# Causal attention on eight cores: the mask only on the diagonal blocks, and the scores in products of 128 columns

## The chip, the cores and the metric

The kernel runs on the 8 cores of one Trainium2 chip. Each core takes 16 of the 128 images and does the same program on them; there is no exchange between cores. The metric is the device time of the slowest core in microseconds, as the median of several executions.

## What is computed

A vision tower: a tokenizer makes 256 tokens of 64 channels from each image, a linear attention follows, then a block of causal attention and a mixture of 8 experts. The change is in the causal attention, with 4 query heads of 16 channels and 2 key heads:

```python
scores = jnp.einsum('bhtd,bhsd->bhts', q, k) / jnp.sqrt(jnp.float32(HD))
causal = jnp.tril(jnp.ones((Tx, Tx), dtype=bool))
scores = jnp.where(causal[None, None], scores, jnp.float32(-1e+30))
att = jax.nn.softmax(scores, axis=-1)
y = jnp.einsum('bhts,bhsd->bhtd', att, v).transpose(0, 2, 1, 3).reshape(Bx, Tx, Cx)
```

Here Tx is 256, so an image and a head have scores of 256 x 256: two blocks of 128 queries by two blocks of 128 keys. The first query block sees only the first key block, through the triangle. The second query block sees the first key block in full and the second through the triangle.

## The kernel before

Four stages share the program: a (tokenizer), b (linear attention), c (causal attention) and d (experts). The stages are generators on every engine, and a list written out by hand (`second_schedule`) says which stage issues its next slot; every engine then works its queue in that order. Stage c fills most of the time from about 265 to 400 us, d begins at about 400 us.

Stage c works on GROUPS = 4 groups t of four images (two pairs of two). A group has 12 slots n, one unit of scores in each: `part, head = divmod(n, 4)`.

- In part 0 (n = 0 to 3) a unit holds the scores of one head for the first query block of all four images, against the first key block: four blocks of 128 columns side by side, 512 columns in all.
- In parts 1 and 2 (n = 4 to 7 and 8 to 11) a unit holds the second query block of the two images of one pair, each against both key blocks: 2 x 256 columns.

A unit is built in one PSUM bank of 128 x 512 float32 (`pS`, three banks in turn). First TensorE multiplies a bf16 identity with a bf16 mask of 512 columns (line 1525), which puts 0 or -1e30 into the bank; then the products of the rotated queries (`QH`, stationary) and keys (`KR`, moving) are added onto it, with start=False: four of 128 columns in part 0 (line 1532), two of 256 columns in parts 1 and 2 (line 1537). The operands are float32, and each such product is recorded as two passes, each with its own weight load. The last product raises scores_ready. The mask has two forms, `mask_b[:, 0]` with a triangle in each of the four blocks, and `mask_b[:, 1]` with zeros and a triangle by turns: [zero, triangle, zero, triangle].

What follows a unit: VectorE takes the negated maximum of each row (`maxima`, line 1757), ScalarE the exponentials with their sums (line 1436), VectorE the reciprocals (line 1764), GpSimd divides (line 1323). Three slots later TensorE transposes the result (line 1551), and ScalarE (even n, line 1444) or VectorE (odd n, line 1770) copies it out of PSUM. TensorE may begin unit n only when the exponentials of unit n - 3 are done, because the bank is then free.

In the same slots lies other work for the groups before and after: projections of queries and keys for t + 1 (lines 1605 and 1610), their rotation on VectorE (lines 1791 and 1814), values (line 1573), the output projection (line 1649), statistics of t + 2 (lines 1722 to 1749), and the router of t - 2 (lines 1825 to 1892). For VectorE most of this stands in slots n = 4 to 11.

Of the kernel before, what the change touches and what calls it, by code (L numbers as in the profile page):

```python
# [1207 lines left out]
def causal_attention_phase(nc, functions, ctx, sem, banks, wpack, cpack, H2, before, flat_loaded):  # L1208


    def sb(name, shape, dt=F32):
        return ctx.enter_context(nc.sbuf_tensor("c_" + name, shape, dt))
# [12 lines left out]
    ident_b = sb("ident_b", [128, 128], BF16)  # L1225
    mask_b = sb("mask_b", [128, 2, 512], BF16)
# [35 lines left out]
    pS = [banks[0], banks[1], banks[5]]  # L1262
# [14 lines left out]
    def wait(eng, name, value):  # L1277

        if value > 0:
            eng.wait_ge(S[name], value)  # L1280
# [229 lines left out]
    def tensor(pe):  # L1510
        pe.wait_ge(S["consts_loaded"], 64)

        def scores(t, u, n):

            part, head = divmod(n, 4)
            if t == 0 and n == 0:
                pe.wait_ge(S["prep_act"], 7)
                pe.wait_ge(before["ht_ready"], GROUPS)
                pe.wait_ge(before["hsq_ready"], GROUPS)
                pe.wait_ge(before["qkv_ready"], 4 * GROUPS)  # L1520
                pe.wait_ge(before["second_scaled"], 4 * GROUPS)
            if n == 0:
                pe.wait_ge(S["kr_ready"], 2 * t + 2)
            wait(pe, "exp_ready", 12 * t + (n - 2))
            nc.tensor.matmul(pS[n % 3][:], ident_b[:], mask_b[:, min(part, 1), :], start=True, stop=False)
            if part == 0:
                pe.wait_ge(heads_loaded[head], 16 * (t + 1))
            q, k = QH[head], KR[u % 2]
            if part == 0:
                for m in range(4):  # L1530
                    o = 256 * (m // 2)
                    last = nc.tensor.matmul(pS[n % 3][:, 128 * m:128 * m + 128], q[:, m % 2, o:o + 128], k[m % 2][:, o:o + 128],
                                            start=False, stop=(m == 3))
            else:
                o = 256 * (part - 1)
                for i in range(2):
                    last = nc.tensor.matmul(pS[n % 3][:, 256 * i:256 * i + 256], q[:, i, o + 128:o + 256], k[i][:, o:o + 256],  # L1537
                                            start=False, stop=(i == 1))
            last.then_inc(S["scores_ready"], 1)

        def transpose_probs(t, n):
# [133 lines left out]
        def step(t, u):  # L1675
            for n in range(12):
                if has(t):
                    scores(t, u, n)
# [36 lines left out]
    def vector(dve):  # L1715
# [239 lines left out]
        for t in range(-2, GROUPS + 3):  # L1955
            yield from step(t, t % 4)

    return Stage(sync, gpsimd, scalar, tensor, vector, signals=S, tiles={"flat": FT, "residual": RES, "gate_rows": GT_ROWS, "ident": c("ident", 128)})


# [554 lines left out]
```

## Time and profile before

| | before |
|---|---|
| time, median of 3 runs | 559.57 us (558.8 to 560.59) |
| profiled execution | 560.53 us, span 558.7 us on core 3 |
| spans of the cores | 553.4 to 558.7 us |
| TensorE matmul busy | 475.4 us, 85% of the span |
| TensorE weight loads busy | 283.9 us, 51% |
| VectorE busy | 384.3 us, 69% |
| ScalarE busy | 294.2 us, 53% |
| GpSimd busy | 275.6 us, 49% |

The profile is of one execution, read on its slowest core. Matmuls are pipelined: a record lasts from the start of one to its modelled end, and neighbours overlap, so what one costs in a dense stretch is the distance from its start to the next start. The granted clock is given as a share of the full 2.4 GHz; 0.5 is 1.2 GHz.

### The profile page before, as it was taken

The page shows a single profiled execution, that of the slowest core. Times are in us where ns is not written, and L with a number is a line of the kernel's source. Part 1 is how long each engine was busy: PE and PEld are TensorE (multiplying, and loading weights), DVE is VectorE, ACT ScalarE, POOL GpSimd, SP SyncE. Part 2 cuts the span into 40 slices and gives each one's busy share as a digit, 9 for nine tenths or more (in the row PEclk, how much of TensorE's full clock was granted, in tenths as well). Part 3 has the DMA queues.
Part 4 walks back from the last instruction along what each step waited for, and adds up shares of the span by engine and source line. Part 5 has one row for each costly group of instructions (what it writes and reads, how often), then busy time and mean ns, then how long its engine had stood idle before and what let it go on. Part 6 is the DMA issues. An engine that isn't in the chain of part 4 may idle for free. (4 is left out here: it accounts for less than half of the span.)

```text
span 558.7 us, 11269 instructions; the slowest of 8 cores (553.4 to 558.7 us)
## 1 busy us (share of the span) xinstructions
PE 475.4 (85%) x4076; PEld 283.9 (51%) x4076; DVE 384.3 (69%) x728; ACT 294.2 (53%) x692; POOL 275.6 (49%) x255
## 2 busy tenths in 40 slices
PE   1789999999989677865997999998758889999997
PEld 1344555555444335643866778776423334444443
DVE  2555899999999695887487595976455575545453
ACT  3366666756643434742467576586634434444342
POOL 0047677568221223783345364656454464666551
PEclk9999999999999795857699999999876999999999
DMA  8980042140000002001201011039200627767600
GB/s 226 337 279 2 2 152 80 74 152 1 3 1 2 1 2 82 11 0 39 77 19 22 2 39 39 23 69 202 42 0 0 126 44 134 145 152 144 125 19 21
DMA packets 17943, 40.39 MB, mean 72 GB/s; under 512 B 6880, under 2 KB 7136, under 8 KB 16864
## 3 DMA queue, kind: packets, MB, share of 16 engines
q1 hardware_dynamic: 17888, 39.67, 28.1%
q8 instruction: 33, 0.54, 0.4%
q14 instruction: 22, 0.18, 0.1%
HBM read 34.29 MB, written 1.18 MB: 63 GB/s over the span
## 5 line engine op out<-in xcount | busy, mean ns | idle before, releaser
L2165 PE MATMUL bank<-h,d_wsb 64*128 64x512 f32 x176 | 91.6, 646 | 14.5 <-DVE d_hidden L2223 10.7
L2122 ACT ACTIVATE d_silu<-bank 128x512 f32<-128x512 f32 x88 | 52.3, 597 | 79.5 <-PE bank L2166 70.8
L1323 POOL TENSOR_TENSOR c_pr<-c_pr,c_rsum 128x512 f32<-128x512 f32 x48 | 50.3, 1049 | 61.3 <-DVE c_rsum L1764 61.0
L1436 ACT ACTIVATE c_pr<-bank,c_mx 128x128 f32<-128x128 f32 (+1 forms) x128 | 52.5, 428 | 44.5 <-DVE c_mx L1757 44.4
L2166 PE MATMUL bank<-d_gate_slots,d_wsb 64*128 64x512 f32 x128 | 67.4, 647 | 0.0
L2223 DVE TENSOR_TENSOR d_more_hidden<-d_silu,bank 128x512 f32<-128x512 f32 x56 | 38.2, 685 | 35.7 <-ACT d_silu L2122 35.3
L407 ACT ACTIVATE a_wbc<-bank 128x512 f32<-128x512 f32 x64 | 34.7, 594 | 40.6 <-PE bank L576 40.6
L2165 PEld LDWEIGHTS bank<-h,d_wsb 64*128 64x128 f32 x176 | 30.5, 195 | 49.2 <-DVE d_hidden L2223 20.6
L650 DVE TENSOR_TENSOR a_prod<-bank,a_q 128x512 f32<-128x512 f32 x64 | 43.8, 685 | 13.9 <-PE bank L554 13.3
L1757 DVE TENSOR_REDUCE c_mx<-bank 128x2 f32<-128x512 f32 (+1 forms) x48 | 32.5, 681 | 22.7 <-PE bank L1537 14.2
L2100 POOL TENSOR_TENSOR d_gate_slots<-h,d_gate_slots 128x512 f32<-128x512 f32 x32 | 40.9, 1290 | 10.9 <-DMA d_gate_slots<-gate_lines 10.9
L658 DVE TENSOR_TENSOR a_vw<-bank,a_wbc 128x512 f32<-128x512 f32 x64 | 43.3, 676 | 3.4 <-PE bank L558 2.5
L2223 DVE TENSOR_TENSOR d_hidden<-d_silu,bank 128x512 f32<-128x512 f32 x32 | 21.9, 686 | 31.7 <-ACT d_silu L2122 31.7
L666 DVE TENSOR_REDUCE a_ag<-a_vw 128x32 f32<-128x512 f32 x64 | 43.2, 676 | 0.0
L2091 POOL TENSOR_TENSOR d_more_hidden<-d_more_hidden,d_gate_slots 128x512 f32<-128x512 f32 x18 | 22.7, 1275 | 41.0 <-DVE d_more_hidden L2223 40.9
L576 PE MATMUL bank<-a_wt,a_csb 64*64 64x512 f32 x256 | 42.4, 600 | 0.0
L1551 PE MATMUL bank<-c_csb,c_pr 128*128 128x128 f32 x192 | 30.2, 281 | 9.8 <-ACT c_pts L1444 4.6
L558 PE MATMUL bank<-a_x,a_w_value 64*64 64x256 f32 x256 | 33.6, 390 | 1.4 <-DVE a_vw L658 1.4
L554 PE MATMUL bank<-a_x,a_w_key 64*64 64x256 f32 x256 | 32.1, 379 | 2.7 <-DVE a_vw L658 2.7
L1537 PE MATMUL bank<-c_kr,c_qh 128*128 128x256 f32 x128 | 32.8, 379 | 0.0
L558 PE MATMUL bank<-a_early,a_w_value 64*64 64x256 f32 x256 | 32.6, 382 | 0.0
L273 POOL TENSOR_TENSOR a_ls<-a_lg,a_mx 128x512 f32<-128x512 f32 x8 | 8.5, 1058 | 48.8 <-DVE a_mx L682 48.8
(240 smaller groups left out, 1175.8 us busy)
## 6 DMA issues: line engine op xcount, KB each, us to landing
a_x<-in_x SPq DMA_DIRECT2D x4, 2048.0 KB, 13.2
d_gate_slots<-gate_lines SPq DMA_DIRECT2D x16, 512.0 KB, 8.9
a_early<-in_x SPq DMA_DIRECT2D x3, 2048.0 KB, 27.7
d_gate_slots<-gate_lines SPq DMA_DIRECT2D x16, 252.0 KB
a_early<-in_x SPq DMA_DIRECT2D x4, 512.0 KB, 10.4
c_qh<-c_qc SPq DMA_DIRECT2D x16, 128.0 KB, 2.3
h<-c_ft SPq DMA_DIRECT2D x16, 128.0 KB, 2.7
d_gate_slots<-gate_lines SPq DMA_DIRECT2D x8, 168.0 KB
```

Of the source, the lines that this page charges most:

```text
L558: last_v = nc.tensor.matmul(pV[j % 2][out_rows, o], w_value[rows, out_rows], patch_row(X[tv % BUFFERS][rows], 2 * g + r), start=True, stop ...
L576: last = nc.tensor.matmul(dst[out_rows, :], csb[rows, a:a + 64], WT[t % 2][rows, :], start=True, stop=True)
L650: nc.vector.tensor_tensor(by_patch(products_of(CHUNKS * t + p)), by_patch(pK[p % 2][:]), over_pixels(Q[t % 2][:, 32 * p:32 * p + 32]), ALU ...
L658: nc.vector.tensor_tensor(VW[j % 2][:], pV[j % 2][:], WBC[j % 4][:], ALU.mult).then_inc(S["vw_ready"], 1)
L666: nc.vector.tensor_reduce(AG[t % 2][:, 32 * g:32 * g + 32], by_patch(VW[j % 2][:]), AX.X, ALU.add).then_inc(S["ag_ready"], 1)
L1323: nc.gpsimd.tensor_tensor(p, p, each(RSUM[n % 4][:, 0:segments], 512 // segments), ALU.mult).then_inc(S["probs_ready"], 1)
L1436: last = nc.scalar.activation(PR[n % 4][:, o], pS[n % 3][:, o], ACT.Exp, bias=MX[n % 3][:, b:b + 1], accum_out=SUM[n % 4][:, b:b + 1])
L2100: nc.gpsimd.tensor_tensor(gates, F2[u][:], gates, ALU.mult).then_inc(S["xg_ready"], 1)
L2122: nc.scalar.activation(SG[k][:], pH1[own(t, n)][:], ACT.Silu).then_inc(S["silu_ready"], 1)
L2165: nc.tensor.matmul(pH1[own(t, n)][:], wsb[gate_rows, cols], F2[u][gate_rows, :], start=True, stop=True)
L2166: last = nc.tensor.matmul(pH3[third(t, n)][:], wsb[up_rows, cols], gated[up_rows, :], start=True, stop=True)
L2223: nc.vector.tensor_tensor(HG[(UNITS * t + n) % RING][:], SG[g % 2][:], pH3[third(t, n)][:], ALU.mult).then_inc(S["hh_ready"], 1)
```

## The change

In parts 1 and 2 the mask product is issued only for the second key block of each image, the two blocks with a triangle: 256 columns in two runs of 128, read from and written to places 256 columns apart. The zeros for the first key block are no longer added. start=True stands on this product as before. The products of queries and keys are cut at the border between the key blocks: four products of 128 columns, two with the same stationary queries one after the other, instead of two of 256. Part 0 is left as it is.

```diff
+        def diagonal(ap):
+
+            return ap.rearrange("p (i k c) -> p i k c", i=2, k=2)[:, :, 1, :]
+
         def scores(t, u, n):
 
             part, head = divmod(n, 4)
@@
             wait(pe, "exp_ready", 12 * t + (n - 2))
-            nc.tensor.matmul(pS[n % 3][:], ident_b[:], mask_b[:, min(part, 1), :], start=True, stop=False)
+            if part == 0:
+                nc.tensor.matmul(pS[n % 3][:], ident_b[:], mask_b[:, 0, :], start=True, stop=False)
+            else:
+                nc.tensor.matmul(diagonal(pS[n % 3][:]), ident_b[:], diagonal(mask_b[:, 1, :]), start=True, stop=False)
@@
             else:
                 o = 256 * (part - 1)
                 for i in range(2):
-                    last = nc.tensor.matmul(pS[n % 3][:, 256 * i:256 * i + 256], q[:, i, o + 128:o + 256], k[i][:, o:o + 256],
-                                            start=False, stop=(i == 1))
+                    for kb in range(2):
+                        m = 256 * i + 128 * kb
+                        last = nc.tensor.matmul(pS[n % 3][:, m:m + 128], q[:, i, o + 128:o + 256], k[i][:, o + 128 * kb:o + 128 * kb + 128],
+                                                start=False, stop=(i == 1 and kb == 1))
             last.then_inc(S["scores_ready"], 1)
```

## Rows read from the trace of the kernel before

**Rows 1.** Stage windows, core 3: busy of each engine (instructions), clock, DMA.
```profile
278.00:392.00 114.00, 107.51 (x890) 84.19 (x889) 85.38 (x188) 76.79 (x271) 61.89 (x59) 0.99 0.26 57
```
**Rows 2.** Timeline, VectorE, core 3: start, us, instruction, idle before and its releaser.
```profile
281.99 0.69 DVE L1757 TENSOR_REDUCE c_mx<-bank 128x2 f32<-128x512 f32 x1 [1.03 <-PE bank L1537]
...
315.79 0.69 DVE L1757 TENSOR_REDUCE c_mx<-bank 128x2 f32<-128x512 f32 x1 [2.43 <-PE bank L1537]
...
321.05 1.20 DVE L1735 TENSOR_SCALAR c_v<-c_v 128x8 f32<-128x8 f32 x1
...
351.33 0.69 DVE L1757 TENSOR_REDUCE c_mx<-bank 128x2 f32<-128x512 f32 x1 [0.68 <-PE bank L1537]
...
381.40 0.69 DVE L1757 TENSOR_REDUCE c_mx<-bank 128x2 f32<-128x512 f32 x1 [1.34 <-PE bank L1537]
```
**Rows 3.** Windows inside the first three pieces, core 3, columns as in rows 1.
```profile
282.00:297.00 15.00, 14.73 (x102) 10.42 (x101) 14.60 (x33) 10.46 (x31) 6.48 (x7) 1.00 0.14 31
316.00:332.00 16.00, 15.75 (x113) 11.61 (x112) 15.61 (x34) 10.03 (x28) 8.47 (x8) 1.00 0.11 25
352.00:368.00 16.00, 15.30 (x115) 11.31 (x113) 15.58 (x34) 10.44 (x28) 10.82 (x9) 1.00 0.15 34
```
**Rows 4.** Timeline, TensorE, core 3: waits at the ends of pieces one to three.
```profile
295.89 0.63 PE L1551 MATMUL bank<-c_csb,c_pr 128*128 128x128 f32 x4 [0.24 <-DVE c_pts L1770]
...
331.44 0.63 PE L1551 MATMUL bank<-c_csb,c_pr 128*128 128x128 f32 x4 [0.25 <-DVE c_pts L1770]
...
364.17 0.63 PE L1551 MATMUL bank<-c_csb,c_pr 128*128 128x128 f32 x4 [0.70 <-DVE c_pts L1770]
```
**Rows 5.** Timeline, TensorE, core 3: units of part 1 and part 0, narrow products.
```profile
317.76 0.38 PE L1525 MATMUL bank<-c_mask_b,c_ident_b 128*128 128x512 bf16 x1
317.98 1.03 PE L1537 MATMUL bank<-c_kr,c_qh 128*128 128x256 f32 x4
318.84 0.60 PE L1551 MATMUL bank<-c_csb,c_pr 128*128 128x128 f32 x4
...
339.94 1.05 PE L1532 MATMUL bank<-c_kr,c_qh 128*128 128x128 f32 x8
340.83 0.60 PE L1551 MATMUL bank<-c_csb,c_pr 128*128 128x128 f32 x4
341.26 1.00 PE L1605 MATMUL bank<-c_w_in,c_urt 128*128 128x64 f32 x8
342.10 1.08 PE L1610 MATMUL bank<-c_urt,c_w_img 128*128 128x512 f32 x2
343.02 0.38 PE L1525 MATMUL bank<-c_mask_b,c_ident_b 128*128 128x512 bf16 x1
```
**Rows 6.** Single lines, cores 3 and 0: duration ns min/median/max, first and last start.
```profile
L1525 PE MATMUL bank<-c_mask_b,c_ident_b x48: 376/379/634, 264.8 to 391.5; 128*128 128x512 bf16 x48
...
L1537 PEld LDWEIGHTS bank<-c_kr,c_qh x128: 190/190/190, 278.3 to 392.1; 128*128 128x128 f32 x128
...
L1525 PE MATMUL bank<-c_mask_b,c_ident_b x48: 376/379/631, 264.0 to 386.9; 128*128 128x512 bf16 x48
```
**Rows 7.** Cores: span and mean granted clock.
```profile
core 0: 554.2 us, clock 0.941
...
core 3: 558.7 us, clock 0.929
```
**Rows 8.** Timeline and window of core 3, then timeline of core 0, TensorE.
```profile
304.88 1.00 PE L1551 MATMUL bank<-c_csb,c_pr 128*128 128x128 f32 x4 [2.35 <-ACT c_pts L1444]
...
310.95 1.03 PE L1537 MATMUL bank<-c_kr,c_qh 128*128 128x256 f32 x4
...
304.90:308.30 3.40, 3.40 (x16) 3.24 (x17) 1.62 (x4) 3.12 (x17) 1.72 (x2) 0.51 0.01 2
...
301.95 0.63 PE L1551 MATMUL bank<-c_csb,c_pr 128*128 128x128 f32 x4 [2.35 <-ACT c_pts L1444]
...
306.37 0.81 PE L1537 MATMUL bank<-c_kr,c_qh 128*128 128x256 f32 x3
```

## The prediction

> **What bounds the kernel now.** I read the busy time by stage first. The attention stage, from about 278 to 392 us on the slowest core, has TensorE busy for 107.5 of 114 us and VectorE for 85.4 [rows 1]. That looks like a stage that TensorE bounds, in which every nanosecond taken from it would count. The timeline of VectorE says otherwise, and it has to be read next. In each of the four groups t there is a long piece in which VectorE never waits. It begins with the last maximum (line 1757) for which VectorE did wait on TensorE, at 281.99, 315.79, 351.33 and 381.40 us [rows 2], and behind each of these its timeline shows no wait for at least 15, 15, 16 and 6 us. In windows inside the first three pieces VectorE is busy for 14.6 of 15.0, 15.6 of 16.0 and 15.6 of 16.0 us [rows 3]. TensorE is as dense there, but at the end of the second and third piece it is TensorE that waits, 0.25 and 0.70 us, for a copy by VectorE (line 1770) [rows 4]; the first piece ends in the same way, with 0.24 us [rows 4]. So there are two kinds of stretch. Between the start of part 1 (n = 4) and VectorE's last wait on TensorE, TensorE sets the pace. Behind that, VectorE's own queue does, and then, until n = 4 of the next group, the chain of ScalarE's exponentials and VectorE's reciprocals.
>
> The even cores are shorter by about 4 us and behave alike; the time is that of the slowest core, so core 3 is read.
>
> **What the mask and the products cost.** Matmul durations overlap, so I take start to start. With both parts at the full clock, a unit of part 1 or 2 reads: mask at 317.76, products at 317.98, next line at 318.84 [rows 5]. The mask of 512 bf16 columns holds TensorE for 0.22 us. The four passes (two products of float32 operands, recorded as two passes each) hold it for 0.86 us, 0.215 each.
>
> The new form of the products is already in the trace, in part 0: eight passes of 128 columns, each with its own weight load, from 339.94 to 340.83 us, 0.89 us [rows 5]. Thus 0.111 us a pass against 0.215 for a pass twice as wide. A weight load lasts 0.190 us by its record [rows 6], yet passes follow every 0.111 us, so the loads are pipelined and hidden. The split costs 0.89 - 0.86 = +0.03 us per unit. There are four more passes and four more loads per unit, 128 of each in 32 units.
>
> The restricted mask has 256 columns. By proportion it takes 0.11 us instead of 0.22, a gain of 0.11. No record shows a mask of that width or a write in two runs, so I bound it. Below: eight passes of only 64 columns, line 1605, take 0.84 us from 341.26 to 342.10, so 0.105 each [rows 5]; a narrow product does not get below that with a load of float32 weights, and the products behind the mask load such weights. The gain is then at most 0.22 - 0.105 = 0.115. Above: the mask stays at 0.22, the gain is nothing. In the middle a load may stick out: the product at 342.10 holds on to 343.02, 0.92 us, where its two passes of 512 columns are worth four of 256, 0.86 (it follows 64-column passes), so up to 0.06 may be given back. I take 0.11, because part 0 shows 128-column passes hiding just such loads, and bf16 identity weights are no longer to load than now.
>
> Net per unit: -0.11 + 0.03 = **-0.08 us**, with ends of -0.02 (a load sticks out) and -0.085, and +0.03 if the mask gains nothing. For all 8 x 4 = 32 units that is 32 x 0.08 = 2.6 us less of TensorE.
>
> **What of it lies on the path.** Only the units ahead of VectorE's last wait in each group: n = 4 and 5 in the first two groups, n = 4 to 6 in the last two (the waits of [rows 2] are for n = 5, 5, 6 and 6, counted by the maxima in each group). These are 2 + 2 + 3 + 3 = 10 units, 10 x 0.08 = **0.8 us**. In the other 22 units, 1.8 us, TensorE gets ahead of a VectorE that has no gap to close. The cover is VectorE's back-to-back work. What TensorE saves there returns as a longer wait for the copy: 6 x 0.08 = 0.48 us is added in each of the first two groups and 5 x 0.08 = 0.40 in the others, so 0.25 should become about 0.73 and 0.70 about 1.1 [rows 4]. If that cover were not there, these units would bring the 1.8 us as well.
>
> Nothing is moved past another engine's work, and no wait is added. The semaphores stay where they are, and the last product of a unit still carries the increment.
>
> Behind 392 us everything hangs on the attention's end. Core 0 issues its last mask at 386.9 us and core 3 at 391.5 [rows 6], 4.6 us apart, and their spans are 554.2 and 558.7 us [rows 7], 4.5 apart. So a shift at the end of attention arrives almost in full: the rest of the program takes 167.3 us on the one and 167.2 on the other.
>
> **A rule that speaks against the change.** The trace has no matmul whose output is in separate runs; the code's mask and products all write one run. The Trainium skill, PSUM — Partial Sum Buffer, section "Specifications (TRN2)", says that any non-contiguous access pattern slows matmuls significantly, and names no factor; the new mask writes two runs of 128 columns with a gap of 128. By that rule the mask would gain nothing or even cost more; no row here can show it.
>
> **The rivals.**
> 1. TensorE bounds the whole stage after all, because VectorE's chain itself shifts with TensorE (one of its operations, on 8 columns, lasts 1.20 us in the second piece [rows 2]; whatever holds it up may fall better). Then all 32 units count: -2.6 us. The dense TensorE in [rows 1] speaks for it; VectorE's gapless pieces [rows 3] against.
> 2. The mask does not get cheaper, so the change does not do what it says: the unit costs +0.03 us, on 10 units +0.3 us. Were a write in two runs to pass at half the pace, 256 columns would take as long as 512 now, which is this same case. Only at a quarter of the pace, 0.43 us for the mask (+0.24 us a unit), would all 32 units count, since TensorE then falls behind VectorE: 32 x 0.24 = +7.7 us.
> 3. The clock, ending slower. At 304.88 us TensorE of core 3 has waited 2.35 us, and then its granted clock is 0.51 (1.2 GHz) until about 308.3 [rows 8]. From there to the products of n = 4 it takes 310.95 - 304.88 = 6.07 us; core 0, with the same wait but the full clock, takes 306.37 - 301.95 = 4.42 [rows 8]. One fall costs 1.65 us on the path. The longer waits at the ends of the second and third groups could bring such a fall there: it decides from the second of them on (2 x 1.65 - 0.8 = +2.5 us); a single one gives +0.85 and stays within the bound. Against it: waits of 1.1 us are less than half of that 2.35, and core 0 kept its clock even so.
> 4. The same mechanism in the other direction: the fall at 304.9 is gone on all odd cores, 0.8 + 1.65 = -2.45 us.
>
> **How the numbers follow.** The profiled execution took 560.53 us, of which 558.7 are the span; the sum is made on that span, and 0.96 us above the median of the three runs, 559.57. I carry the difference to the median: 559.57 - 0.8 = **558.8 us**. About 0.3%, 1.7 us, is what a measurement of this kernel can tell from no change. Chances: the forecast 0.63; rival 1, at 557.0, 0.14; rival 2 at +0.3 us, 559.9, 0.08, and its dear form at +7.7, 567.3, 0.02; rival 3 with two falls at +2.5, 562.1, 0.07; rival 4, at 557.1, 0.06. The forecast and the cheap form of rival 2 stay within 0.3%, save some 0.01 on the fast side and 0.01 on the slow side for the scatter of medians. So faster 0.21, same 0.69, slower 0.10. The range takes in rivals 1 and 4 below and a single fall of the clock above (559.57 + 0.85 = 560.4): 556.9 to 560.5, and leaves out 0.1 above and a little below. The ends of the unit's cost alone (10 x -0.085 to 10 x 0.03) reach from 558.7 to 559.9.
>
> **What would show it.** Right: masks of parts 1 and 2 followed by their product after 0.11 us; eight passes in 0.89; TensorE's busy time lower by about 2.6 us; waits ahead of line 1551 near 0.7 and 1.1 us at the ends of groups two and three; the last mask some 0.8 us earlier. Wrong: a mask at 0.2 us or more (rival 2); the stage shorter by 2 us or more with waits for line 1770 unchanged (rival 1); a granted clock of about 0.5 in a new place between 308 and 390 us (rival 3), or 1.0 at 305 us on the odd cores (rival 4). The prediction is wrong above all if VectorE's pieces get shorter themselves.

## The result, and the profile after

The changed kernel has a median of 558.8 us against 560.01 us for the kernel before, in runs taken in turn; the ratio is 0.9975 with a 95% interval of 0.9964 to 0.9987, so between 0.7 and 2.0 us less. The profiled execution took 558.22 us, with a span of 556.4 us on core 4. That core is read here against core 3 of before: they are the slowest of their executions, and their clock falls in the same places (more on this below).

The page of the kernel after, busy time (share of the span) and instructions:

```profile
PE 471.3 (85%) x4204; PEld 287.6 (52%) x4204; DVE 384.3 (69%) x728; ACT 294.2 (53%) x692; POOL 275.7 (50%) x255
```

Only TensorE has changed. It has 128 matmuls and 128 weight loads more than before (4204 against 4076), as many as the cut adds in 32 units. VectorE and ScalarE are busy for the same time to 0.1 us. TensorE's busy time is 4.1 us lower than in the profile before; on all cores that share one pattern of the clock (explained below) and over two executions of each kernel the means are 473.5 and 470.7 us, 2.8 us apart, near the 2.6 of the forecast.

The timeline of TensorE, core 4, kernel after, with columns as in [rows 4]. The first four lines answer to [rows 5], the next three to [rows 4], the one at 303.04 to [rows 8]:

```profile
317.20 1.02 PE L1619 MATMUL bank<-c_urt,c_w_img 128*128 128x512 f32 x2
318.06 0.27 PE L1532 MATMUL bank<-c_mask_b,c_ident_b 128*128 128x256 bf16 x1
318.17 1.06 PE L1546 MATMUL bank<-c_kr,c_qh 128*128 128x128 f32 x8
319.07 0.60 PE L1560 MATMUL bank<-c_csb,c_pr 128*128 128x128 f32 x4
...
294.04 0.63 PE L1560 MATMUL bank<-c_csb,c_pr 128*128 128x128 f32 x4 [0.69 <-DVE c_pts L1779]
...
303.04 0.99 PE L1560 MATMUL bank<-c_csb,c_pr 128*128 128x128 f32 x4 [2.35 <-ACT c_pts L1444]
...
329.44 0.63 PE L1560 MATMUL bank<-c_csb,c_pr 128*128 128x128 f32 x4 [0.71 <-DVE c_pts L1779]
...
361.95 0.63 PE L1560 MATMUL bank<-c_csb,c_pr 128*128 128x128 f32 x4 [1.09 <-DVE c_pts L1779]
```

Mask to product is now 318.17 - 318.06 = 0.11 us where it was 0.22, and the eight narrow passes reach to 319.07, 0.90 us where four wide ones took 0.86. A unit takes 1.01 us instead of 1.08. The waits at the ends of the first three pieces are 0.69, 0.71 and 1.09 us instead of 0.24, 0.25 and 0.70: what TensorE saves behind VectorE's last wait comes back there as idle time.

The timeline of VectorE, core 4, kernel after: the maxima that wait for TensorE, from the second one of part 1 in group one on (answers to [rows 2]):

```profile
277.84 0.69 DVE L1766 TENSOR_REDUCE c_mx<-bank 128x2 f32<-128x512 f32 x1 [1.71 <-PE bank L1546]
...
280.14 0.69 DVE L1766 TENSOR_REDUCE c_mx<-bank 128x2 f32<-128x512 f32 x1 [0.95 <-PE bank L1546]
...
313.80 0.69 DVE L1766 TENSOR_REDUCE c_mx<-bank 128x2 f32<-128x512 f32 x1 [2.35 <-PE bank L1546]
...
349.10 0.69 DVE L1766 TENSOR_REDUCE c_mx<-bank 128x2 f32<-128x512 f32 x1 [0.60 <-PE bank L1546]
...
375.79 0.69 DVE L1766 TENSOR_REDUCE c_mx<-bank 128x2 f32<-128x512 f32 x1 [1.24 <-PE bank L1546]
...
379.10 0.69 DVE L1766 TENSOR_REDUCE c_mx<-bank 128x2 f32<-128x512 f32 x1 [1.33 <-PE bank L1546]
```

The line of before that answers to the one at 375.79 (core 3):

```profile
378.09 0.69 DVE L1757 TENSOR_REDUCE c_mx<-bank 128x2 f32<-128x512 f32 x1 [1.32 <-PE bank L1537]
```

The distances between them tell where the gain is. From 280.14 to 313.80 it is 33.66 us, and was 33.80; two units of the path lie between. From 313.80 to 349.10 it is 35.30, was 35.54; three units. From 349.10 to 375.79 it is 26.69, was 26.76; from there to 379.10 it is 3.31, was 3.31. So group four gave 0.07 us where its three units should give 0.23.

Windows of the kernel after, core 4, columns as in [rows 1], for the stage and inside the second piece (answer to [rows 1, 3]):

```profile
278.00:392.00 114.00, 105.21 (x1016) 88.66 (x1014) 86.56 (x191) 78.17 (x273) 62.58 (x59) 0.99 0.27 57
...
314.00:330.00 16.00, 15.29 (x137) 12.43 (x136) 15.61 (x34) 10.11 (x29) 8.48 (x8) 1.00 0.12 28
```

TensorE lost 2.3 us of busy time in the stage. In the second piece VectorE is busy for 15.61 of 16 us as before, with TensorE at 15.29 instead of 15.75.

### The profile page after: what moved, and what is told of

Same layout as the page of the kernel before. It is cut to its first block and busy times, and to the rows that moved or that the text cites. A ratio compares the mean times of both kernels' runs of the same rounds, so it can differ in the third digit from the quotient of the medians.

```text
span 556.4 us, 11525 instructions; the slowest of 8 cores (551.0 to 556.4 us)
## 1 busy us (share of the span) xinstructions
PE 471.3 (85%) x4204; PEld 287.6 (52%) x4204; DVE 384.3 (69%) x728; ACT 294.2 (53%) x692; POOL 275.7 (50%) x255
## 5 line engine op out<-in xcount | busy, mean ns | idle before, releaser
L1546 PEld LDWEIGHTS bank<-c_kr,c_qh 128*128 128x128 f32 x256 | 31.1, 192 | 6.1 <-issue 6.0
L1546 PE MATMUL bank<-c_kr,c_qh 128*128 128x128 f32 x256 | 33.8, 275 | 0.0
```

What stands on the lines that cost most here:

```text
L1546: last = nc.tensor.matmul(pS[n % 3][:, m:m + 128], q[:, i, o + 128:o + 256], k[i][:, o + 128 * kb:o + 128 * kb + 128], start=False, stop=( ...
```

## How the experiments are measured

From one execution to the next, even of the same kernel, the start of the attention moves, by up to 3.8 us on one core (core 5 of the kernel before: 267.1 and 263.3 us). The length of the stretch from the first to the last product of queries and keys holds to 0.3 us on cores with the same pattern of the clock, and the change acts inside it, so I read that stretch on every core, from the first and last starts of its lines. Single lines of TensorE, first those of before (core 3; core 0 goes from 264.4 to 387.8), then of after (core 4):

```profile
L1532 PE MATMUL bank<-c_kr,c_qh x128: 270/275/421, 265.2 to 373.5; 128*128 128x128 f32 x128
...
L1537 PE MATMUL bank<-c_kr,c_qh x128: 379/379/379, 278.5 to 392.3; 128*128 128x256 f32 x128
```

```profile
L1539 PE MATMUL bank<-c_kr,c_qh x128: 270/275/422, 263.7 to 371.3; 128*128 128x128 f32 x128
...
L1546 PE MATMUL bank<-c_kr,c_qh x256: 275/275/275, 276.7 to 390.1; 128*128 128x128 f32 x128
```

That is 392.3 - 265.2 = 127.1 us before and 390.1 - 263.7 = 126.4 after. Core 0 of before has 123.4. The two lengths belong to two patterns of the granted clock, which windows of the kernel before show (core 3, then core 0):

```profile
259.00:275.00 16.00, 11.05 (x53) 9.57 (x53) 7.50 (x17) 6.85 (x25) 4.35 (x4) 0.68 0.01 2
299.00:309.00 10.00, 7.65 (x75) 6.98 (x74) 6.18 (x13) 5.28 (x26) 4.83 (x5) 0.83 0.00 1
```

```profile
259.00:275.00 16.00, 10.63 (x70) 9.13 (x71) 9.35 (x21) 8.29 (x36) 5.26 (x6) 0.89 0.07 18
299.00:309.00 10.00, 7.65 (x79) 6.06 (x77) 6.19 (x14) 7.14 (x36) 5.88 (x6) 1.00 0.01 2
```

Long cores, as I call them, have the clock at 1.2 GHz for longer at the start (0.68 of the window, against 0.89) and once more at about 303 us (0.83 against 1.00); short cores keep 2.4 GHz there. A few cores lie between (core 5 of before, 125.1 us) and are left aside. The slowest core is nearly always a long one. All stretches below are compared within one pattern. Figures for whole runs are ratios to the kernel before, run in turn with it on the same chip.

## The experiments

**The kernel before once more, and the kernel after once more.** No edit.

> The kernel before, unchanged. It tells what of the 1.2 to 1.4 us is chance. In the profile of before the attention's first product began at 264.2 to 267.1 us on the eight cores, in that of the changed kernel at 262.6 to 265.4, 1.6 us earlier on the mean, although nothing ahead of it is changed. If that is chance, this run shows a mean as low as 263.5 in one profile or another, or at least a spread between executions of the order of 1 us, and a ratio of 1.000 within 0.2%. If the changed program somehow starts attention sooner, this run lies at 265 again. Ahead of that the stretch from the first to the last product of the scores should be 126.9 to 127.1 us on cores whose clock falls at 264 for 10 us and again at 304, and 123.4 on cores without these falls.

> The changed kernel, once more. Stretch from first to last product 126.4 us on cores with both falls of the clock, 0.6 us less than before. If the change is worth only that, the ratio is 0.9987; if something else comes on top, it stays at 0.9975 beside a same_again of 1.000.

Before: 1.0015 (1.0002 to 1.0028). After: 0.9993 (0.998 to 1.0006). The unchanged kernel comes out 0.15% apart from itself, so the 0.25% of the first measurement hold scatter, and the second shows 0.1%. The mean start of the attention over the eight cores, 265.0 us in the profile of before and 263.7 in that of after, is 263.9 in this execution of the unchanged kernel: its shift is chance. The stretches are tight: long cores 126.9 to 127.1 us before (five cores) and 126.3 to 126.5 after (five), as in the first pair. The change is worth 0.6 us there, in both executions of each kernel.

**The change only on the units of the path, and only on the others.** The two kernels part the 32 units by the line of the prediction. For the first:

```diff
             if part == 0:
                 nc.tensor.matmul(pS[n % 3][:], ident_b[:], mask_b[:, 0, :], start=True, stop=False)
-            else:
+            elif n <= (5 if t < 2 else 6):
                 nc.tensor.matmul(diagonal(pS[n % 3][:]), ident_b[:], diagonal(mask_b[:, 1, :]), start=True, stop=False)
+            else:
+                nc.tensor.matmul(pS[n % 3][:], ident_b[:], mask_b[:, 1, :], start=True, stop=False)
```

The products follow the same condition; the second kernel has `n > (5 if t < 2 else 6)` instead.

> The changed form only in the 10 units ahead of VectorE's last wait on TensorE in each group (n = 4 and 5 in the first two groups, 4 to 6 in the last two); the other 22 as before. Theory of the prediction, VectorE covers the others: the stretch from first to last product is that of after_again, 126.4 us with both falls, and the waits for the copy at the ends of groups one to three stay at 0.24, 0.25 and 0.70 us. Rival, TensorE bounds all: only 10/32 of the gain, so 0.2 us instead of 0.6. TensorE's busy time falls by 10 x 0.08 = 0.8 us.

> The changed form only in the other 22 units. Theory of the prediction: no gain, the stretch stays at 127.0 us with both falls (123.4 without), and the waits for the copy grow by 6 x 0.08 = 0.46 us to 0.70 in groups one and two and by 5 x 0.08 = 0.4 to 1.1 in group three. Rival: 22/32 of the gain, 0.4 us, and the waits as before.

The timeline of TensorE in the kernel with the other 22 units changed (core 3), and then in the kernel with the 10 units of the path changed (core 3): the ends of the pieces.

```profile
294.25 0.63 PE L1567 MATMUL bank<-c_csb,c_pr 128*128 128x128 f32 x4 [0.70 <-DVE c_pts L1786]
...
329.79 0.63 PE L1567 MATMUL bank<-c_csb,c_pr 128*128 128x128 f32 x4 [0.72 <-DVE c_pts L1786]
...
362.53 0.63 PE L1567 MATMUL bank<-c_csb,c_pr 128*128 128x128 f32 x4 [1.09 <-DVE c_pts L1786]
```

```profile
294.74 0.63 PE L1567 MATMUL bank<-c_csb,c_pr 128*128 128x128 f32 x4 [0.23 <-DVE c_pts L1786]
...
330.13 0.63 PE L1567 MATMUL bank<-c_csb,c_pr 128*128 128x128 f32 x4 [0.26 <-DVE c_pts L1786]
...
362.62 0.63 PE L1567 MATMUL bank<-c_csb,c_pr 128*128 128x128 f32 x4 [0.70 <-DVE c_pts L1786]
```

With only the 22 covered units the waits take on the length of the full change, and the long cores have 126.9 to 127.0 us, as before: nothing gained. With only the 10 units of the path the waits stay as before, and the long cores have 126.3 to 126.5: the whole gain. Short cores say the same: 122.7 to 122.8 with the 10 units changed, 123.4 before, and 123.4 on three of the four short cores with the 22 (the fourth, 124.5, has a fall of the clock at the end of the stretch, of which more below). The ratios, 0.9991 (0.9978 to 1.0003) and 0.9996 (0.9981 to 1.0011), cannot part the two; the stretches and the waits do. So does the span of all eight cores in the mean over the executions that stand in the ratios: 555.1 us before and 555.5 once more, 554.1 with the 10 units, 555.0 with the 22, 553.9 with all 32. (That mean moves by more than 0.6 us because the short cores also take less time behind the stretch: 165.0 us with the 10 units, 166.2 to 166.4 on three of the four short ones before.) Rival 1 falls.

Distances on one short core of each kernel, from the first product to the maxima of VectorE for which it waits, and to the last product:

| us | before, core 0 | after, core 0 | 10 units, core 4 | 22 units, core 4 |
|---|---|---|---|---|
| to n = 5 of group one | 14.67 | 14.52 | 14.49 | 14.68 |
| to n = 5 of group two | 32.14 | 32.01 | 32.00 | 32.15 |
| to n = 6 of group three | 35.54 | 35.31 | 35.30 | 35.54 |
| to n = 6 of group four | 30.08 | 30.00 | 29.98 | 30.08 |
| to the last product | 10.97 | 11.96 | 10.93 | 10.95 |

The first three lines hold to 0.1 us and mostly to 0.02 on all short cores. The 10 units give about 0.15, 0.15, 0.23 and 0.08 us, the 22 nothing.

**The cut without the restricted mask.**

```diff
-            if part == 0:
-                nc.tensor.matmul(pS[n % 3][:], ident_b[:], mask_b[:, 0, :], start=True, stop=False)
-            else:
-                nc.tensor.matmul(diagonal(pS[n % 3][:]), ident_b[:], diagonal(mask_b[:, 1, :]), start=True, stop=False)
+            nc.tensor.matmul(pS[n % 3][:], ident_b[:], mask_b[:, min(part, 1), :], start=True, stop=False)
```

> The full mask of 512 columns as before, only the products in parts 1 and 2 cut into four of 128 columns. A unit should cost 0.22 + 0.89 us from start to start, 0.03 more than before, whatever theory holds. On 8 to 10 units that is 0.2 to 0.3 us more for the stretch from the first to the last mask; the waits for the copy at the ends of groups one to three shrink by up to 6 x 0.03 = 0.2 us, from 0.24, 0.25 and 0.70 to about 0.06, 0.07 and 0.55.

0.9987 (0.9967 to 1.0008). Long cores have 127.2 to 127.4 us and short ones 123.7 to 123.8, so +0.2 to +0.4: the cut costs what the sum gave it, about 0.03 on each unit of the path. The waits for VectorE at the ends of pieces one and two are gone, and the third is 0.57 us. The other half, the restricted mask with products of 256 columns, was not tried.

**No mask product in parts 1 and 2.**

```diff
-            nc.tensor.matmul(pS[n % 3][:], ident_b[:], mask_b[:, min(part, 1), :], start=True, stop=False)
+            if part == 0:
+                nc.tensor.matmul(pS[n % 3][:], ident_b[:], mask_b[:, 0, :], start=True, stop=False)
...
-                                            start=False, stop=(i == 1))
+                                            start=(i == 0), stop=(i == 1))
```

> The kernel before with the mask product left out in parts 1 and 2 (the first product clears the bank instead), so those scores are not masked. This more than doubles the saving per unit, 0.22 us. VectorE theory: 10 units count, 2.2 us less than before, and the waits for the copy grow by 6 x 0.22 = 1.3 us to 1.5 in groups one and two. Rival, TensorE bounds all: 32 x 0.22 = 6.9 us less.

0.9959 (0.994 to 0.9978). The dose is 0.22 us a unit instead of 0.08. Long cores have 125.4 to 125.5 us, 1.6 less, and two short ones 121.5 to 121.6, 1.8 less: divided by 0.22 these are 7 and 8 units (on the long cores the end of the stretch has a new fall of the clock, 0.83 from 386 to 396 us on core 1, which takes a little back). The waits for VectorE's copy grow to 1.26, 1.48 and 1.28 us. At nearly three times the dose the pieces still hide all of what lies behind them; 32 units would have given 7.0 us. That the ratio, 2.3 us, meets the 2.2 expected is in part chance: the long cores have 1.6 of it in the stretch, and take 164.8 to 165.0 us behind it, where the kernel before takes 166.0 to 166.4.

**What is the cover made of? VectorE relieved.** If VectorE alone sets the pace of the pieces, then taking two operations off it, about 1 us each, must shorten them. The sums of the rotated keys for the next group go from VectorE to GpSimd, in the kernel before and in the kernel after.

```diff
+        def rotate_key(t, u, i):
+            pool.wait_ge(S["kc_ready"], 2 * t + (i + 1))
+            pool.wait_ge(S["ks_ready"], 2 * t + (i + 1))
+            wait(pool, "scores_ready", 12 * (t - 1))
+            nc.gpsimd.tensor_tensor(KR[u % 2][i][:], KC[i][:], KS[i][:], ALU.add).then_inc(S["kr_ready"], 1)
...
+                if n in (9, 10) and t >= 0 and has(t + 1):
+                    rotate_key(t + 1, u + 1, n - 9)
...
-                        rotate_key(t + 1, u + 1, 0)
+                        if t < 0:
+                            rotate_key(t + 1, u + 1, 0)
```

> The kernel before, with the sum of the two rotated key halves (line 1814, two operations of 1.0 to 1.1 us in each of three groups on VectorE, in the middle of its gapless piece) given to GpSimd for all groups but the first. VectorE theory: its pieces get shorter by about 2 us in each of groups one to three; TensorE's waits of 0.24, 0.25 and 0.70 us for the copy vanish, and TensorE bounds the pieces: 1.2 us less, if nothing at the start of the next group waits for the keys. Rival, TensorE bounds already: within 0.2 us of before.

> The same move in the changed kernel: the cover is taken away. VectorE theory: the 18 units of groups one to three that lay under VectorE's pieces or ahead of them now all count, as do the waits of 0.69, 0.71 and 1.09 us: 2.5 us less than after_again, and about 2.3 us less than kr_pool_before (24 units x 0.08 and the three of the last group), where the change without the move brought 0.6. Rival, the units never were covered: the difference to kr_pool_before stays 0.6 us.

1.0053 (1.0029 to 1.0076) and 0.9993 (0.9977 to 1.001). It gave nothing: the long core of the first has 127.4 us (0.4 more than before) and short ones 123.7 (0.3 more), the long ones of the second 126.7 to 126.9 (0.3 to 0.4 more than after). So between the two the change is worth 0.6 us of stretch again, where 2.3 were expected. The ratios are 0.6% or 3.4 us apart, and that would mislead: most of it lies behind the stretch, where the two slowest cores of the first kernel take 168.5 and 168.6 us with a granted clock of 0.50 from 404 to 428 us, the long cores of the second 166.3 to 166.4 with 0.64. Why the clock is lower there is open. The timeline of TensorE, first kernel, core 5, shows why the relief gave nothing:

```profile
294.34 0.38 PE L1533 MATMUL bank<-c_mask_b,c_ident_b 128*128 128x512 bf16 x1 [0.46 <-ACT c_pr L1444]
...
330.17 0.39 PE L1533 MATMUL bank<-c_mask_b,c_ident_b 128*128 128x512 bf16 x1 [0.47 <-POOL c_kr L1366]
...
363.03 0.39 PE L1533 MATMUL bank<-c_mask_b,c_ident_b 128*128 128x512 bf16 x1 [0.57 <-POOL c_kr L1366]
```

The wait for VectorE is gone, and at the same place stands a wait for ScalarE's exponentials or for the key sum on its new engine. ScalarE has a stall of its own in the first two pieces; its timeline in the kernel before (core 3) shows the first:

```profile
292.37 1.28 ACT L75 ACT_TABLE_LOAD   x1
293.67 0.21 ACT L1416 ACTIVATE c_rs<-c_rv 128x8 f32<-128x8 f32 x1
293.78 0.28 ACT L1420 ACTIVATE c_sdm<-c_mu,c_eps_rms 128x8 f32<-128x8 f32 x1
294.08 1.28 ACT L75 ACT_TABLE_LOAD   x1
295.38 0.47 ACT L1436 ACTIVATE c_pr<-bank,c_mx 128x256 f32<-128x256 f32 x1
```

Two table loads around two small roots, 3.0 us without an exponential; the next pair starts at 328.00. VectorE is not the only cover: it ends the first piece nearly together with ScalarE, and in the other two GpSimd's sum is as late as VectorE's was.

**VectorE and ScalarE relieved.** As above, and the roots are taken as exp(0.5 ln x), whose two functions share a table with the exponential of the scores.

```diff
-                functions.load(Functions.ROOT)
-                nc.scalar.activation(RS[:], RV[:], ACT.Sqrt).then_inc(S["rs_ready"], 1)
+                root(0, t + 3, RS, RV, "rs_ready")
...
+        def root(k, t, dst, src, done, **how):
+            functions.load(Functions.LOGARITHM_EXPONENTIAL)
+            nc.scalar.activation(LOGS[k][:], src[:], ACT.Ln, **how).then_inc(S[f"log{k}_ready"], 1)
+            act.wait_ge(S[f"log{k}_ready"], t)
+            nc.scalar.activation(dst[:], LOGS[k][:], ACT.Exp, scale=0.5).then_inc(S[done], 1)
```

> kr_pool_before, in which the sum of the key halves stands on GpSimd, and besides ScalarE's square roots as exp(0.5 ln x), from the table that its exponentials use: the two table loads of 1.28 us at slot 8 of each group are gone. In kr_pool_before VectorE was relieved of 2 us a group and nothing came of it; its pieces then ended in waits for ScalarE (1.39, 0.90, 0.97 us) and TensorE waited for the exponentials and for GpSimd's key sum. Theory now: three engines end the piece almost together, VectorE, and just behind it ScalarE with its table loads and GpSimd. Then this kernel, relieved of both, is 1.5 to 3 us faster than before. Rival: VectorE's relief was worth nothing because TensorE holds the pace within the group; then it stays within 0.5 us of kr_pool_before.

> The same in the changed kernel. With the cover really gone, the units behind VectorE's last wait count too: up to 24 units of groups one to three and some of group four, so 1.5 to 2.2 us less than kr_logs_before, where the change alone took 0.6 us off the stretch. If the difference is 0.6 again, the cover is not what these two edits took away.

0.9961 (0.9945 to 0.9976) and 0.9897 (0.9874 to 0.9921); medians 557.4 and 554.15 us. Now the same change is worth 3.2 us in the whole run. With VectorE alone relieved the whole runs differed by as much, so it is again the stretch that has to tell. In the kernel before, so relieved, TensorE no longer waits at the ends of the first two pieces; the first wait there is that at the end of the third, 0.57 us for GpSimd's key sum at 362.67 (core 1). The stretch shows how much comes from more units counting: cores with the fall of the clock at 303 us have 122.8 to 123.2 us without the change and 121.7 with it, 1.3 us in the mean; those without the fall 122.7 (one core) and 120.5 to 121.1, so 1.6 to 2.2. At least half of the 2.5 us that TensorE saves arrives, instead of a quarter, and instead of the 0.6 with VectorE alone relieved. The rest of the 3.2 us goes with the clock as far as one execution of each shows: the fall at about 303 us is on seven of eight cores without the change and on two of eight with it. That the change took it away is not shown. Windows of the relieved kernel without the change (core 4) and with it (core 4):

```profile
299.00:309.00 10.00, 7.79 (x77) 7.31 (x75) 6.60 (x14) 6.58 (x34) 5.16 (x5) 0.83 0.01 3
```

```profile
299.00:309.00 10.00, 7.77 (x85) 6.76 (x77) 6.28 (x14) 6.66 (x34) 5.16 (x5) 1.00 0.01 3
```

**The fills of the expert stage's tile earlier.** In the kernels before and after, TensorE has a wait of 2.35 us that ends at 303 to 305 us, and VectorE, in the kernel before, has spent 298.54 to 301.92 us on four fills (lines 2215 and 2216). They are the slot of stage d that the list places behind group one. This kernel is the one after, with that slot behind n = 3 of group one:

```diff
-    parts += ["c"] * 2 + ["b"] + ["c"] * (c_slots - 2) + ["d"] + ["c"] * (3 * c_slots - 6 + 9) + ["d"] * d_units
+    parts += ["c"] * 2 + ["b"] + ["c"] * 2 + ["d"] + ["c"] * (c_slots - 4) + ["c"] * (3 * c_slots - 6 + 9) + ["d"] * d_units
```

> The changed kernel with the four memsets of the gate slots on VectorE issued behind slot n = 3 of the first group instead of behind its last slot. Between groups one and two VectorE spends about 3 us on them (298.5 to 301.9 before), and TensorE then waits 2.35 us; at n = 4 of the first group VectorE has 1.8 and 1.0 us free. If the chain through VectorE is what TensorE waits for, the wait of 2.35 us shrinks to under 0.5, the fall of the clock at 302 to 305 us that follows it on half of the cores is gone, and the time is 2 us shorter, 3.7 on the cores that had the fall: a ratio of 0.991 to 0.994. If the wait has another cause, it stays.

0.9959 (0.9945 to 0.9973), a smaller gain than the 0.991 to 0.994 expected. The wait of 2.35 us is gone and no core has the fall at 303 us, and the stretch is 3.2 us shorter on long cores (123.2 to 123.3) and 2.5 on three short ones (121.3). But the short ones give it back behind the attention. Windows there, kernel after (core 0, a short one), then this kernel (core 5, a short one):

```profile
392.00:404.00 12.00, 8.08 (x104) 5.71 (x101) 5.02 (x12) 7.36 (x13) 4.58 (x4) 1.00 0.03 5
404.00:428.00 24.00, 14.22 (x60) 5.84 (x62) 14.65 (x24) 9.26 (x14) 12.64 (x10) 0.79 0.00 0
```

```profile
392.00:404.00 12.00, 9.34 (x67) 6.06 (x67) 2.98 (x5) 6.50 (x8) 2.46 (x2) 0.71 0.01 2
404.00:428.00 24.00, 16.57 (x60) 6.54 (x62) 14.68 (x24) 8.16 (x12) 12.63 (x10) 0.64 0.00 0
```

From the last product to the end the one takes 553.2 - 389.2 = 164.0 us, the other 168.6, with its clock at 1.2 GHz for far longer. The spans of the cores go from 551.0 to 556.4 us after to 552.2 to 554.9 here: the longest span gains 1.5 us, the shortest loses 1.2.

**All together.** The relieved kernel with the change and the earlier fills.

> kr_logs_after with the memsets of early_clear moved ahead as well. early_clear took the wait of 2.35 us away and the fall of the clock that followed it (ratio 0.9959 against before). If the gains add up, 0.990 to 0.993. If TensorE becomes the bound in every group, its waits between 280 and 380 us fall below 1 us in all.

0.9865 (0.9842 to 0.9887), a larger gain than the 0.990 to 0.993 expected, median 552.08 us: 7.6 us below the kernel before, and below the kernel after too. The stretch is 118.6 to 118.9 us on all cores, and seven of the eight take 163.4 to 163.5 us behind it.

## Why the prediction was right, and where its sum was off

*The unit.* Mask 0.22 to 0.11 us, products +0.03, net -0.08: all three as worked out. The restricted mask passes at full pace, so rival 2 did not occur, neither form. The Trainium skill, PSUM — Partial Sum Buffer, section "Specifications (TRN2)", warns of any non-contiguous pattern. The measurement decides: two runs of 128 float32 columns with a gap of 128 cost nothing extra here, 256 columns in 0.11 us where 512 without a gap take 0.22.

*Path and cover.* That no unit behind VectorE's last wait counts was shown by undoing either half. The waits came out at 0.71 and 1.09 us for a forecast of about 0.73 and 1.1.

*The number.* That the median is the forecast's 558.8 us to the tenth is luck. The forecast took 0.8 us from a median of 559.57; the kernel before had 560.01 in the comparison, 1.2 us above the result, and the stretch holds 0.6 of these.

*The mis-sized term* is the number of units, "2 + 2 + 3 + 3 = 10 units, 10 x 0.08 = 0.8 us". The stretch got shorter by 0.6 us, the worth of 8 units. Groups one to three gave their seven, and group four about one of its three. The step that failed is to take a wait of VectorE for TensorE as proof that TensorE sets the pace there. The timeline of TensorE before, core 3, and after, core 4, from the products of n = 5 to those of n = 6 in group four:

```profile
377.02 1.03 PE L1537 MATMUL bank<-c_kr,c_qh 128*128 128x256 f32 x4
377.89 0.60 PE L1551 MATMUL bank<-c_csb,c_pr 128*128 128x128 f32 x4
378.32 1.96 PE L1649 MATMUL bank<-c_wsb,c_yt 128*128 128x64 f32 x16
380.12 0.38 PE L1525 MATMUL bank<-c_mask_b,c_ident_b 128*128 128x512 bf16 x1
380.33 1.03 PE L1537 MATMUL bank<-c_kr,c_qh 128*128 128x256 f32 x4
```

```profile
374.70 1.06 PE L1546 MATMUL bank<-c_kr,c_qh 128*128 128x128 f32 x8
375.59 0.60 PE L1560 MATMUL bank<-c_csb,c_pr 128*128 128x128 f32 x4
376.06 2.00 PE L1658 MATMUL bank<-c_wsb,c_yt 128*128 128x64 f32 x16
377.90 0.27 PE L1532 MATMUL bank<-c_mask_b,c_ident_b 128*128 128x256 bf16 x1
378.01 1.06 PE L1546 MATMUL bank<-c_kr,c_qh 128*128 128x128 f32 x8
```

Both stretches last 3.31 us. The mask is 0.10 shorter, the products are 0.02 longer, the output projection starts 0.04 later behind the transposes and takes 0.04 longer itself. It reads c_yt, whose copy ScalarE starts at 377.63 and 375.41 us, straight behind exponentials. The kernel without the mask product, in which TensorE saves most, shows the wait plainly. TensorE and then ScalarE, core 1:

```profile
376.60 0.60 PE L1552 MATMUL bank<-c_csb,c_pr 128*128 128x128 f32 x4
377.21 2.00 PE L1650 MATMUL bank<-c_wsb,c_yt 128*128 128x64 f32 x16
...
376.56 0.60 ACT L1449 ACTIVATE c_yt<-bank 128x512 f32<-128x512 f32 x1
```

The projection starts 0.61 us behind the start of the transposes, which take 0.43 in the kernel before. From the start of the copy to that of the projection it is 0.72 us with the cut alone, 0.69 before, 0.65 after and 0.65 without the mask, and from the start of the copy to the end of the projection 2.48 to 2.49 us in all four. So it is ScalarE that TensorE follows at that point, and what unit n = 5 saves is lost there; which of the projection's passes waits is open.

Unit n = 4 of group four is lost before that. VectorE did not even wait for its scores: its maximum at 376.00 us of before has no wait. Behind its products TensorE goes on to the values (line 1573 before, 1582 after), which read the copies of the transposed result, and these start 1.05 us after the products of n = 4 before and 1.17 after. The kernel without the mask has a wait of 0.24 us for ScalarE's copy at that place. Only n = 6 is left of the three.

*The pieces.* "Behind that, VectorE's own queue does" was too simple. VectorE does cover the 22 units, but relieving it alone gained nothing; ScalarE's table loads and GpSimd's key sum are right behind it.

*The clock.* Rival 4 did not occur: five of the eight cores of the kernel after still fall at 303 us. Rival 3 named the waits at the ends of groups two and three, and no fall came there. But its sign, a low clock in a new place, was met on four cores in group four, the three short ones and core 3. Window of the kernel after, core 0:

```profile
380.00:391.00 11.00, 8.51 (x80) 7.61 (x79) 7.15 (x15) 8.13 (x22) 8.31 (x8) 0.84 0.59 118
```

The same window of before has a clock of 1.00 on core 0. TensorE had waited 0.52 us at 383.20 and 1.97 at 386.82 there, where core 0 of before waited 0.29 and 1.89. The longer waits alone do not decide it: they stand on all cores with the 22 units changed, and two of the eight fell; with the 10 units they are 0.29 and 1.89, and none fell. The fall makes the stretch of the short cores 123.6 to 123.9 us, 0.2 to 0.5 longer than before in spite of the gain, but they take 164.0 to 164.2 us to the end instead of 166.4 (core 0 before: 554.2 - 387.8). That helps cores that do not set the time. On long cores stretch and rest together are 0.4 us shorter, from means of 293.15 to 292.8 us over both executions of each kernel. The forecast let a shift at the end of the attention arrive almost in full; 0.2 of the 0.6 us is lost behind it.

So of the 1.2 us between the medians of the first comparison, 0.4 to 0.6 have a cause that was shown. The rest is within the 0.15% by which the unchanged kernel came out apart from itself, and in the second comparison the kernel after was 0.07% below the kernel before.

## What to carry to other kernels

Split a small change by place, not only by kind: one kernel with it where you think it counts and one with it where you think it is hidden, and read the waits of the hidden half. A wait for an engine shows that it is late, not that its own work made it so; look at what released it. Where several engines end a stretch together, a saving on one is worth little until the others are relieved; here the change brought 0.6 us of its 2.5 in the kernel as it was, and 1.3 to 2.2 once VectorE and ScalarE had been relieved.

## What the runs showed of the hardware that I had not expected

- The clock patterns belong to an execution, not to a core. Before, the odd cores had the fall at about 303 us; in the next execution of the same kernel cores 1, 2, 3, 4 and 6 had it. The wait of 2.35 us is on all cores of the kernel after: core 4 goes to 1.2 GHz behind it (0.83 in the window from 299 to 309 us), core 0 does not (1.00).
- With a wait removed, a fall of the clock stood in a dearer place: the short cores with the earlier fills won 2.5 us in the attention and took 4.6 us more behind it.
- Eight passes of 128 float32 columns, each with its own weight load of 0.19 us by its record, follow each other every 0.11 us; each is recorded with 0.275 us. Four more passes with their four weight loads, for the same columns in all, cost 0.03 us.
- ScalarE's table loads take 1.28 us each, and two of them stand around two roots of 0.2 to 0.3 us: with logarithm and exponential in one table four of the 18 in the program are gone, and together with the moved key sum that is a ratio of 0.9961, where the moved key sum alone gave 1.0053.
